# A decoder layer on eight cores: k and v projected early, k spread into a buffer of its own, weight loads issued by ScalarE, low halves made by VectorE

## The chip, the cores and the metric

The kernel runs on the 8 cores of one Trainium2 chip. Each core computes two of the 16 sequences, all with the same program and without talking to each other. The metric is the device time of the slowest core in microseconds.

The engines are named as the profile names them: PE is TensorE, DVE VectorE, ACT ScalarE, POOL GpSimd, SP SyncE; PEld is TensorE's weight load, and SPq or ACTq an engine's instruction queue.

## The reference

x is (16, 256, 512). Three residual blocks follow, each ending in a LayerNorm:

```
x = LN(x + traj(x, G))        # G: 256 guidance vectors of 512
x = LN(x + xattn(x, ctx))     # 16 heads of 32, causal; heads by reshape(B, 16, 256, 32), no transpose
x = LN(x + ffn(x))            # w1 (2048, 512), depthwise conv of 3 taps along the sequence, silu, w2
```

traj takes the differences of neighbouring positions, normalises them, weighs them by position in a window of 8 and by tanh of their length, and blends each with a softmax mix of the guidance vectors. xattn has q from x and k, v from ctx, each with a bias. In ffn weights are ternary (rounded over their mean absolute value) and activations are rounded to 8 bits per row.

Because heads are cut by a plain reshape, head h of q, k and v is positions 16h to 16h+15 of the projected rows, cut into 32-wide pieces: a projection has to be spread by DMA before attention can use it.

## The kernel before, in words

The work of every engine is an order written out by hand; engines meet only through semaphores. The batches of a core are 0 and 1 (b, a, c or f in the code). Precision is kept by pairs of fp16 halves: a value's high half is a cast made by ACT, its low half the difference, and a product is three matmuls (SPLITS).

*Weights.* 17 pieces of 1 MB pass through three buffers (rawb, RAW = 3), in the order of the list `pieces`. The first three are Wv, Wk, Wq ("split"), then w2 four times and w1 four times for their absolute means ("mean", "both"), Wp ("wp"), then w1 and w2 again where the buffer has been reused ("quant"). `stage(k)` issues the load of piece k once the buffer's last user is done; it is SP that runs it (L344). `prepare(k)` on ACT makes the high half or the absolute mean; POOL's `split_low` (L586) and `ctx_low` (L593) make the low halves of weights and context. When all eight means are there, PE sums them over partitions (`weight_sums`) and DVE makes the scales (`weight_scales`); `quantise` then is one step on ACT (L672) and one on DVE (L1038) per piece.

*Prologue.* The guidance vectors are squared (ACT, L860), normalised and transposed; batch by batch the differences (DVE, L1077) are transposed and multiplied with them (PE, L1461), DVE finds the shift (L1110 to L1112), ACT takes exp, `own_low` (DVE, L1131) and its kin prepare the window sums, PE makes them (`traj_window`, `traj_sum`), and `traj_norm` (ACT, L684) writes x1. The projections are "units" of one PSUM bank each, in the order of the list UNITS: `proj_v`, `proj_qk("k", ...)`, `proj_x1T` (transposes of x1) and `proj_qk("q", ...)`. ACT makes the high part of each result (`proj_high`, `v_copy`), DVE the low one (`proj_low`).

*Spreading.* `shuffle_k(b)` and `shuffle_q(b)` issue 12 DMAs of 64 KB each on SP (L379), from qkn into kx and qx, with runs of 64 bytes. v goes through memory: `store_v` (L357), then, once that has landed, `shuffle_v` with 8 DMAs (L364). kx and qx are views of `work`, the room of the trajectory's arrays, so `shuffle_k` also waits for that batch's x1 (a_x1). Wp is spread by 12 DMAs (`spread_wp`), and the attention's output by 12 a batch (`spread_out`, L404). All stand in one list on SP, with the weight loads between them.

*Attention.* Eight units u of four heads, four units a batch. Per unit PE makes three banks of scores (`att_scores`), DVE their row maxima (`att_max`, L1179), PE transposes the maxima, ACT and DVE write them as two halves (`att_rowmax`, `att_maxlow`), PE makes the transposed scores less the maxima (`att_shifted`), ACT takes exp (`att_exp`, L780), PE multiplies with v and with ones (`att_values`, L1644), and DVE divides (`att_norm`, L1191 and L1193). `att_out` (ACT) and `att_low` (POOL, L539) write the halves of the result through `by_positions` and `as_positions`, which here read neighbouring elements and write with a step of 16. The first scores of a batch wait for its k and q to have landed. q of batch 1 is projected inside the attention. `out_proj` multiplies with Wp.

*Feed-forward.* After `mid_norm` the rows are rounded to integers, transposed, and `ffn_up` (L1695) makes 16 tiles of hidden channels a batch. ACT takes the centre tap (`up_centre`), DVE the side taps (`up_sides`, L1233), ACT silu; DVE takes the maxima over channels (`hid_max`, L1242), DVE and POOL the products with the row's scale (`hid_mult`, L1259 and L547), ACT widens (`hid_wide`), and `ffn_down` and the last LayerNorm follow.

## Time and profile before

| | us |
|---|---|
| median of 3 runs (264.44 to 266.28) | 265.73 |
| the profiled execution | 263.81 |
| its span, first to last instruction, slowest core (core 2) | 262.0 |
| spans of the eight cores | 254.2 to 262.0 |
| busy in the span: PE, DVE, ACT, POOL | 182.0, 169.2, 148.8, 62.6 |
| mean granted TensorE clock of the cores, share of full speed | 0.861 to 0.885 |

The span and every row are those of the slowest core in the profiled execution; the median belongs to runs without a profile. The busy time of an engine is not its share of the end: it says only what the engine did somewhere.

### The profile page before, as it was taken

The numbers are of one execution on the slowest core, as the hardware profiler recorded it, in microseconds if no ns is written. First come the engines' busy times: TensorE is split into PE (matmuls) and PEld (weight loads), VectorE is DVE, ScalarE is ACT, GpSimd is POOL, SyncE is SP. The second block draws the span as 40 slices with busy tenths as digits, with TensorE's granted clock in tenths as the row PEclk, the third lists the DMA queues.
The fourth block names the chain that finished last, engine by engine and source line by source line (L and its number), as shares of the span: only waits on it lengthen the run. The fifth ranks groups of instructions, "written<-read, shape, count | busy, mean of one in ns | idle before, by whom it ended". The sixth has DMA issues, their size and how long they took to land.

```text
span 262.0 us, 3646 instructions; the slowest of 8 cores (254.2 to 262.0 us)
## 1 busy us (share of the span) xinstructions
PE 182.0 (69%) x1340; PEld 118.3 (45%) x1340; DVE 169.2 (65%) x283; ACT 148.8 (57%) x211; POOL 62.6 (24%) x70
## 2 busy tenths in 40 slices
PE   0449569999708599913989697369986559509880
PEld 0437134875405486501556254246764448403430
DVE  0698997555002497811586418975898789998872
ACT  2558378969136466440263077875867446718372
POOL 6217752661000000630021015320020000160522
PEclk9999959999956689975799899858997799956996
DMA  5999575997897528476763596036000000000013
GB/s 147 284 295 305 165 230 163 218 320 101 96 278 86 86 71 232 57 92 85 142 150 83 159 272 256 0 83 199 0 3 0 0 0 3 1 0 0 0 40 120
DMA packets 75669, 31.57 MB, mean 120 GB/s; under 512 B 60354, under 2 KB 66562, under 8 KB 75012
## 3 DMA queue, kind: packets, MB, share of 16 engines
q1 hardware_dynamic: 75652, 31.34, 48.9%
q8 instruction: 10, 0.16, 0.3%
q14 instruction: 7, 0.06, 0.1%
HBM read 22.95 MB, written 2.10 MB: 96 GB/s over the span
## 4 chain that ended last, share of the span: by engine, by line
SPq 28%; DVE 22%; PE 20%; ACT 11%; DMA 9%; issue 7%; POOL 2%; ACTq 0%; DVEq 0%; POOLq 0%
SPq L379 18%; SPq L404 6%; DVE parts L1242 6%; DVE work L1233 3%; DMA ident<-in_c_ident 3%; PE ps_y L1695 3%; DMA rawb<-in_w1T 3%; DVE parts L1259 3%; SPq L364 2%; ACT q8a L650 2%; DMA rawb<-in_w2T 2%; PE ps_o L1644 2%; PE ps_x L1714 2%; DVE work L1131 2%; ACT parts L639 2%
## 5 line engine op out<-in xcount | busy, mean ns | idle before, releaser
L1179 DVE TENSOR_REDUCE nmax<-ps_x 128x2 f32<-128x512 f32 (+1 forms) x24 | 16.0, 687 | 17.8 <-PE ps_x L1572 14.0
L1695 PE MATMUL ps_f<-ctxb,w 128*128 128x256 f16 x128 | 19.1, 319 | 5.9 <-DVE work L1233 3.4
L539 POOL TENSOR_TENSOR parts<-qkn,parts 128x256 f16<-128x256 f32 x8 | 10.8, 1416 | 48.0 <-ACT parts L639 48.0
L650 ACT ACTIVATE q8a<-rawb 128x2048 int8<-128x2048 f32 x8 | 15.3, 1908 | 11.3 <-DMA rawb<-in_w1T 11.1
L672 ACT ACTIVATE q8a<-rawb,wsc 128x2048 int8<-128x2048 f32 x8 | 16.0, 1999 | 8.3 <-DMA rawb<-in_w1T 6.0
L493 POOL TENSOR_TENSOR sm<-sm,halves 128x1 f32<-128x1 f32 (+1 forms) x14 | 8.8, 627 | 45.4 <-DVE sm L1071 41.0
L1695 PEld LDWEIGHTS ps_f<-ctxb,w 128*128 128x128 fp8e4 x128 | 14.2, 113 | 10.5 <-DVE work L1233 4.0
L547 POOL TENSOR_TENSOR work<-work,rows 128x1024 f32<-128x1024 f32 x3 | 8.1, 2700 | 44.6 <-ACT rows L639 44.6
L586 POOL TENSOR_TENSOR wv<-rawb,wv 128x2048 f16<-128x2048 f32 x2 | 8.2, 4075 | 42.9 <-ACT wv L639 42.9
L780 ACT ACTIVATE qkn<-ps_y 128x512 f32<-128x512 f32 x12 | 7.1, 594 | 19.5 <-PE ps_y L1613 18.1
L1242 DVE TENSOR_REDUCE parts<-work 128x256 f32<-128x3072 f32 (+1 forms) x4 | 14.7, 3668 | 3.6 <-ACT work L835 3.6
L1191 DVE RECIPROCAL qkn<-ps_o 128x256 f32<-128x256 f32 x8 | 14.0, 1755 | 4.3 <-PE ps_o L1644 4.2
L1714 PE MATMUL ps_f<-w,work 128*128 128x512 fp8e4 x32 | 9.1, 442 | 9.7 <-ACT work L639 9.7
L1233 DVE SCALAR_TENSOR_TENSOR work<-ps_f,taps,work 128x255 f32<-128x255 f32 x32 | 13.8, 478 | 2.2 <-ACT work L828 1.9
L1168 DVE SCALAR_TENSOR_TENSOR qkn<-ps_f,bkc,qkn 128x256 f16<-128x256 f32 x4 | 1.8, 480 | 19.3 <-ACT qkn L759 19.3
L639 ACT ACTIVATE work<-parts 128x1024 bf16<-128x1024 int8 x8 | 8.5, 1057 | 10.1 <-DVE parts L1259 9.9
L1541 PE MATMUL ps_f<-parts,wk 128*128 128x256 f16 x48 | 8.1, 346 | 7.7 <-ACT ctxb L639 7.7
L1569 PE MATMUL ps_x<-maskc,identb 128*128 128x512 bf16 x8 | 3.7, 462 | 13.6 <-issue 13.6
L1038 DVE TENSOR_SCALAR w<-q8a 128x2048 fp8e4<-128x2048 int8 x8 | 10.7, 1358 | 2.5 <-ACT q8a L672 2.5
L835 ACT ACTIVATE work<-work 128x1024 f32<-128x1024 f32 x8 | 8.4, 1054 | 5.9 <-DVE work L1233 5.9
L780 ACT ACTIVATE pt<-ps_y 128x512 f32<-128x512 f32 x12 | 7.9, 669 | 6.8 <-PE ps_y L1613 5.5
L828 ACT ACTIVATE work<-ps_f,cbc,taps 128x256 f32<-128x256 f32 x16 | 8.0, 560 | 6.4 <-PE ps_f L1695 6.3
(247 smaller groups left out, 492.5 us busy)
## 6 DMA issues: line engine op xcount, KB each, us to landing
rawb<-in_w2T SPq DMA_DIRECT2D x8, 1024.0 KB, 7.8
rawb<-in_w1T SPq DMA_DIRECT2D x5, 1024.0 KB, 10.8
work<-qkn SPq DMA_DIRECT2D x48, 64.0 KB, 2.4
wp<-wv SPq DMA_DIRECT2D x12, 128.0 KB, 2.3
ox<-parts SPq DMA_DIRECT2D x24, 64.0 KB, 2.1
xin<-in_x SPq DMA_DIRECT2D x2, 512.0 KB, 7.4
work<-in_xn SPq DMA_DIRECT2D x2, 512.0 KB, 8.4
ctxb<-in_ctxT SPq DMA_DIRECT2D x2, 512.0 KB, 12.9
```

The lines of the kernel that those rows point to most:

```text
L379: sp.dma_start(dst[32 * r:32 * r + 32, :, 32 * c:32 * c + 32], src[32 * c:32 * c + 32, part].rearrange("p g t i -> p g (t i)")).then_inc(l ...
L404: sp.dma_start(ox[32 * r:32 * r + 32].rearrange("p (u g) s -> p u g s", g=4)[:, :, g], osp[b][32 * g:32 * g + 32, part].rearrange("p u i c ...
L639: return act.activation(dst, src, ACT.Copy, scale=scale)
L650: act.activation(q8[m % 2], raw[k % RAW], ACT.Abs, accum_out=msum[:, 4 * (kind[-1] == "2") + i:4 * (kind[-1] == "2") + i + 1]).then_inc(pr ...
L672: act.activation(q8[m % 2], raw[k % RAW], ACT.Identity, scale=wsc[:, s:s + 1]).then_inc(prep_q8, 1)
L780: act.activation(pt[u % 2][:, s], ps_y[:, (3 * u + s) % 2], ACT.Exp, scale=HEAD_SCALE).then_inc(d_e, 1)
L1179: dve.tensor_reduce(dst, ps_x[:, (3 * u + s) % 2].rearrange("p (g k) -> p g k", g=heads), AX.X, ALU.max).then_inc(d_mx, 1)
L1191: dve.reciprocal(on[u % 2], ps_o[:, S:2 * S]).then_inc(d_ri, 1)
L1233: last = stt(dst, src, taps[:, ht, tap:tap + 1], dst, ALU.mult, ALU.add)
L1242: dve.tensor_reduce(hm[c][:, half], h[c][:, groups].rearrange("p t s -> p s t"), AX.X, ALU.max, apply_absolute_value=True).then_inc(f_mx[c ...
L1695: last = mm(banks[j % len(banks)][:, i * S:(i + 1) * S], w1[:, kt, ht * P:(ht + 1) * P], xqT[c][:, part, kt], start=(kt, part) == (0, 0), ...
L1714: last = mm(ps_c[f][:, t], hq[f][:, ht, t * P:(t + 1) * P], w2[:, ht], start=ht == 0, stop=ht == HT - 1)
```

## The change

k, not v, is the first piece and the first unit; k of both batches and v of both come before x1 and q. kx is a tensor of its own (`keys`), so the wait for x1 goes; `diag`, used at the end, becomes a view of it. Wp is the sixth piece instead of the twelfth, which moves the four loads of w1 from pieces 7 to 10 to pieces 8 to 11. `stage` moves to ACT's list, `split_low` and `ctx_low` to DVE's. q of batch 1 is projected ahead of the first scores. `as_positions` and `by_positions` swap their last two dimensions: the output is written in its order and read with a step of 8. The lists of the attention and of the feed-forward part are reordered too: quantising of pieces 9 to 12 happens on both engines during the attention, that of 13 and 14 on ACT before the last exps; in the feed-forward part of DVE, `up_sides(1, 0)` to `(1, 2)` come ahead of `up_sides(0, 7)`, `hid_max(0, 1)` after `up_sides(1, 5)`, and `hid_max(1, 1)` ahead of the first `hid_mult`. POOL's scratch for DMA descriptors is made smaller. The diff, cut to its core:

```diff
+        keys = sb("keys", [P, B, 2048])
+        for b in range(B):
+            kx.append(keys[0:96, b].bitcast(F16).rearrange("p (h q) -> p h q", q=P))
...
-        diag = sb("diag", [P, B, TT, P])
+        diag = keys[:, 0, 0:B * TT * P].rearrange("p (f t q) -> p f t q", f=B, t=TT)
...
         def as_positions(t):
-            return t.rearrange("p (T c i) -> p T c i", T=2, c=C)
+            return t.rearrange("p (T c i) -> p T i c", T=2, c=C)
 
         def by_positions(t):
-            return t.rearrange("p (T i) c -> p T c i", T=2)
+            return t.rearrange("p (T i) c -> p T i c", T=2)
 
         def by_halves(t):
...
-        split_src = [w.rearrange("(t p) n -> p t n", p=P) for w in (WvT, WkT, WqT, WpT)]
-        split_dst = [wv, wk, wq, wv]
+        split_src = [w.rearrange("(t p) n -> p t n", p=P) for w in (WkT, WvT, WqT, WpT)]
+        split_dst = [wk, wv, wq, wv]
         first = 4 - RAW
-        pieces = ([("split", i) for i in range(3)] + [("mean2", i) for i in range(4)]
-                  + [("mean1", i) for i in range(first)] + [("both1", i) for i in range(first, 4)] + [("wp", 0)]
+        pieces = ([("split", i) for i in range(3)] + [("mean2", i) for i in range(2)] + [("wp", 0)]
+                  + [("mean2", i) for i in range(2, 4)]
+                  + [("mean1", i) for i in range(first)] + [("both1", i) for i in range(first, 4)]
                   + [("quant1", i) for i in range(first)] + [("quant2", i) for i in range(4)])
...
-        UNITS = [("v", 0, 0), ("v", 0, 1), ("k", 0, 0), ("k", 0, 1), ("v", 1, 0), ("v", 1, 1),
-                 ("k", 1, 0), ("k", 1, 1), ("x", 0, 0), ("x", 0, 1), ("q", 0, 0), ("q", 0, 1),
-                 ("x", 1, 0), ("x", 1, 1), ("q", 1, 0), ("q", 1, 1)]
-        BANK = [i if b == 1 else (2 if kind in "vk" else 4) + i for kind, b, i in UNITS]
+        UNITS = [(kind, b, i) for kind, b in (("k", 0), ("v", 0), ("k", 1), ("v", 1), ("x", 0), ("q", 0), ("x", 1),
+                                              ("q", 1)) for i in range(2)]
+        BANK = [i + (2 if kind == "k" else 4 if kind == "v" else 0 if b else 2 if kind == "x" else 4)
+                for kind, b, i in UNITS]
         PART = {"k": 0, "x": 2, "q": 4}
...
             def shuffle_k(b):
                 sp.wait_ge(b_lo[b], PART["k"] + 2)
-
-                sp.wait_ge(a_x1[b], 1)
                 shuffle(kx[b], kn[b], (0, 0, 1), k_in[b])
...
+            load_ident()
             load_guides()
             load_x(0)
-            load_ident()
             load_biases()
+            load_ctx(0)
             load_x(1)
-            load_ctx(0)
-            stage(0)
             load_window()
-            stage(1)
+            load_masks()
             load_ctx(1)
+            store_v(0)
+            shuffle_v(0)
+            shuffle_k(0)
             load_taps()
-            stage(2)
-            stage(3)
-            load_masks()
-            stage(4)
-            stage(5)
-            stage(6)
-            stage(7)
-            store_v(0)
-            stage(8)
-            shuffle_k(0)
-            stage(9)
-            stage(10)
+            shuffle_k(1)
             shuffle_q(0)
-            shuffle_v(0)
-            stage(11)
             store_v(1)
-            shuffle_k(1)
             shuffle_q(1)
+            spread_wp()
             shuffle_v(1)
-            spread_wp()
             spread_out(0, 0)
             spread_out(0, 1)
-            stage(12)
-            stage(13)
-            stage(14)
-            stage(15)
             spread_out(1, 0)
             spread_out(1, 1)
-            stage(16)
...
-            def split_low(i):
-
-                k = WP if i == 3 else i
-                pool.wait_ge(prep_hi, i + 1)
-                tt(split_dst[i][:, 1], raw[k % RAW].rearrange("p (t n) -> p t n", t=DT), split_dst[i][:, 0],
-                   ALU.subtract).then_inc(raw_done[k % RAW], 1)
-
-                pool.wait_ge(*piece_done(k))
-
-            def ctx_low(b):
-                pool.wait_ge(b_chi[b], 1)
-                tt(cT[b][:, 1], ctxt[b], cT[b][:, 0], ALU.subtract).then_inc(b_clo[b], 1)
-
-                pool.wait_ge(b_clo[b], 1)
...
-            ctx_low(0)
             lengths(1)
-            split_low(0)
-            split_low(1)
-            split_low(2)
             weights(0)
+            unit_half()
             rstd_traj(0)
+            weights(1)
+            rstd_traj(1)
             ones_ox()
             zero_nmr()
-            weights(1)
-            ctx_low(1)
-            rstd_traj(1)
-            split_low(3)
...
+            def stage(k):
+
+                kind, i = pieces[k]
+                if k >= RAW:
+                    act.wait_ge(*piece_done(k - RAW))
+                dst = raw[k % RAW]
+                if kind in ("split", "wp"):
+                    src, dst = split_src[i if kind == "split" else 3], dst.rearrange("p (t n) -> p t n", t=DT)
+                elif kind[-1] == "1":
+                    src = w1r[:, i, :]
+                else:
+                    src, dst = w2r[:, 4 * i:4 * i + 4, :], dst.rearrange("p (t n) -> p t n", t=4)
+                act.dma_start(dst, src).then_inc(raw_in[k % RAW], 16)
...
+            stage(0)
+            prepare(0)
+            stage(1)
             guide_squares()
             guide_high()
+            ctx_high(0)
+            guide_parts()
+            stage(2)
+            diff_high(0)
             squares(0)
-            guide_parts()
-            diff_high(0)
+            wp_bias_high()
+            squares(1)
+            stage(3)
+            diff_high(1)
             traj_tanh(0)
-            ctx_high(0)
-            squares(1)
-            diff_high(1)
-            prepare(0)
-            own_high(0)
+            proj_high("k", 0, 0)
             prepare(1)
             traj_exp(0)
+            own_high(0)
+            ctx_high(1)
+            stage(4)
             traj_tanh(1)
-            ctx_high(1)
             weights_high(0)
+            own_high(1)
             prepare(2)
+            proj_high("k", 0, 1)
             v_copy(0, 0)
-            own_high(1)
+            prepare(3)
             window_high(0)
+            v_copy(0, 1)
             traj_exp(1)
-            v_copy(0, 1)
+            stage(6)
+            prepare(4)
             weights_high(1)
-            prepare(3)
-            prepare(4)
+            stage(5)
+            proj_high("k", 1, 0)
+            proj_high("k", 1, 1)
+            stage(7)
+            prepare(6)
             window_high(1)
+            v_copy(1, 0)
+            traj_norm(0)
+            stage(9)
+            v_copy(1, 1)
             prepare(5)
-            proj_high("k", 0, 0)
-            traj_norm(0)
-            proj_high("k", 0, 1)
             proj_high("x", 0, 0)
             proj_high("x", 0, 1)
-            prepare(6)
-            wp_bias_high()
+            stage(8)
+            prepare(7)
             proj_high("q", 0, 0)
-            prepare(7)
+            stage(10)
+            traj_norm(1)
             proj_high("q", 0, 1)
             prepare(8)
-            traj_norm(1)
-            v_copy(1, 0)
+            proj_high("x", 1, 0)
+            proj_high("x", 1, 1)
+            stage(11)
             prepare(9)
-            v_copy(1, 1)
             prepare(10)
-            proj_high("k", 1, 0)
-            proj_high("k", 1, 1)
-            proj_high("x", 1, 0)
-            quantise(8)
-            proj_high("x", 1, 1)
+            proj_high("q", 1, 0)
+            proj_high("q", 1, 1)
+            prepare(11)
+            att_rowmax(0)
             quantise(9)
-            quantise(10)
-            proj_high("q", 1, 0)
-            att_rowmax(0)
-            proj_high("q", 1, 1)
+            att_rowmax(1)
             att_exp(0, 0)
...
+            split_low(0)
             guide_norms()
+            guide_low()
             differences(0)
-            guide_low()
             bias_parts()
+            ctx_low(0)
             guide_parts()
+            differences(1)
             diff_low(0)
-            differences(1)
             magnitudes(0)
+            magnitudes(1)
             blends(0)
+            traj_shift(0)
             diff_low(1)
-            traj_shift(0)
             traj_weights(0)
+            coefficients(0)
+            split_low(1)
+            blends(1)
             own_low(0)
-            coefficients(0)
-            magnitudes(1)
             weights_low(0)
-            blends(1)
             traj_shift(1)
             traj_weights(1)
-            window_low(0)
-            coefficients(1)
-            own_low(1)
-            weights_low(1)
-            traj_out(0, 0)
-            traj_out(0, 1)
-            traj_moments(0)
-            window_low(1)
+            ctx_low(1)
             proj_low("k", 0, 0)
             proj_low("k", 0, 1)
+            window_low(0)
+            split_low(2)
+            coefficients(1)
+            traj_out(0, 0)
+            own_low(1)
+            traj_out(0, 1)
+            weights_low(1)
+            traj_moments(0)
+            wp_bias_low()
+            proj_low("k", 1, 0)
+            proj_low("k", 1, 1)
+            window_low(1)
+            traj_out(1, 0)
+            split_low(3)
             proj_low("x", 0, 0)
             proj_low("x", 0, 1)
-            traj_out(1, 0)
             traj_out(1, 1)
+            traj_moments(1)
             proj_low("q", 0, 0)
-            traj_moments(1)
             proj_low("q", 0, 1)
-            proj_low("k", 1, 0)
+            proj_low("x", 1, 0)
+            proj_low("x", 1, 1)
+            proj_low("q", 1, 0)
+            proj_low("q", 1, 1)
             weight_sums()
             weight_scales()
-            proj_low("k", 1, 1)
-            proj_low("x", 1, 0)
             att_max(0, 0)
             att_max(0, 1)
             att_max(0, 2)
-            proj_low("x", 1, 1)
-            quantise(8)
-            quantise(9)
             att_max(1, 0)
-            wp_bias_low()
             att_max(1, 1)
             att_maxlow(0)
-            proj_low("q", 1, 0)
             att_max(1, 2)
-            proj_low("q", 1, 1)
             att_max(2, 0)
             att_max(2, 1)
-            att_maxlow(1)
             att_max(2, 2)
             att_max(3, 0)
+            att_maxlow(1)
...
-                pe.wait_ge(*piece_done(0))
+                pe.wait_ge(*piece_done(1))
...
-                    pe.wait_ge(*piece_done(1))
+                    pe.wait_ge(*piece_done(0))
+                    pe.wait_ge(b_clo[b], 1)
                     w, src = wk, cT[b]
...
-                        pe.wait_ge(*done_of(("k", 0, i)))
+                        pe.wait_ge(*done_of(("x", 0, i)))
...
+            proj_qk("k", 0, 0)
             diff_transposed(1)
             traj_dots(0)
             traj_sums(0)
+            proj_qk("k", 0, 1)
             traj_dots(1)
             proj_v(0, 0)
-            traj_window(0)
             traj_sums(1)
             proj_v(0, 1)
+            traj_window(0)
+            proj_qk("k", 1, 0)
             traj_sum(0, 0)
             traj_sum(0, 1)
+            proj_qk("k", 1, 1)
+            proj_v(1, 0)
             traj_window(1)
-            proj_qk("k", 0, 0)
-            proj_qk("k", 0, 1)
+            proj_v(1, 1)
             traj_sum(1, 0)
             proj_x1T(0, 0)
             proj_x1T(0, 1)
             traj_sum(1, 1)
             proj_qk("q", 0, 0)
             proj_qk("q", 0, 1)
-            proj_v(1, 0)
-            proj_v(1, 1)
-            proj_qk("k", 1, 0)
-            proj_qk("k", 1, 1)
-            weight_sums()
             proj_x1T(1, 0)
+            proj_x1T(1, 1)
+            proj_qk("q", 1, 0)
+            proj_qk("q", 1, 1)
             att_scores(0, 0)
             att_scores(0, 1)
-            proj_x1T(1, 1)
+            weight_sums()
             att_scores(0, 2)
             att_scores(1, 0)
             att_scores(1, 1)
             att_maxT(0)
...
-    nc = bacc.Bacc("TRN2", target_bir_lowering=False, num_devices=1)
+    nc = bacc.Bacc("TRN2", target_bir_lowering=False, num_devices=1, dynamic_dma_scratch_size=2048)
```

## Rows read from the trace of the kernel before

**Rows 1.** The page: its first line, and the chain that ended last.

```profile
span 262.0 us, 3646 instructions; the slowest of 8 cores (254.2 to 262.0 us)
...
SPq 28%; DVE 22%; PE 20%; ACT 11%; DMA 9%; issue 7%; POOL 2%; ACTq 0%; DVEq 0%; POOLq 0%
SPq L379 18%; SPq L404 6%; DVE parts L1242 6%; DVE work L1233 3%; DMA ident<-in_c_ident 3%; PE ps_y L1695 3%; DMA rawb<-in_w1T 3%; DVE parts L1259 3%; SPq L364 2%; ACT q8a L650 2%; DMA rawb<-in_w2T 2%; PE ps_o L1644 2%; PE ps_x L1714 2%; DVE work L1131 2%; ACT parts L639 2%
```

**Rows 2.** Windows by stage: stretch, length, busy us (instructions) by engine, clock, DMA.

```profile
core 2: us, PE busy (x) PEld busy (x) DVE busy (x) ACT busy (x) POOL busy (x), PEclk, DMA share, GB/s
0.00:88.00 88.00, 57.06 (x344) 37.69 (x344) 46.87 (x89) 53.80 (x84) 31.75 (x33) 0.90 0.81 202
88.00:112.00 24.00, 23.93 (x225) 16.25 (x225) 18.80 (x28) 13.89 (x21) 4.08 (x1) 0.88 0.57 117
112.00:122.00 10.00, 0.07 (x2) 0.00 (x0) 0.31 (x1) 2.53 (x3) 2.36 (x2) 0.61 0.75 90
122.00:165.00 43.00, 37.73 (x371) 21.35 (x371) 25.22 (x40) 19.21 (x28) 7.40 (x12) 0.89 0.63 166
165.00:249.00 84.00, 57.84 (x376) 40.79 (x376) 71.20 (x111) 52.83 (x70) 13.12 (x11) 0.84 0.08 23
```

**Rows 3.** SP: durations of L379 (min/median/max ns), then its timeline (start, us).

```profile
L379 SPq DMA_DIRECT2D work<-qkn x48: 586/672/5393, 53.7 to 119.7; - x48
...
53.68 13.58 SPq L379 DMA_DIRECT2D work<-qkn  x12
...
68.49 17.05 SPq L379 DMA_DIRECT2D work<-qkn  x12
85.58 6.30 SPq L364 DMA_DIRECT2D vx<-v_scratch  x8
...
93.20 27.21 SPq L379 DMA_DIRECT2D work<-qkn  x24
```

**Rows 4.** Timeline of PE: start, us, line, operation, idle before it and releaser.

```profile
88.05 0.58 PE L1569 MATMUL ps_x<-maskc,identb 128*128 128x512 bf16 x1 [3.51 <-issue]
...
93.02 5.72 PE L1541 MATMUL ps_f<-parts,wq 128*128 128x256 f16 x48
...
102.62 0.38 PE L1569 MATMUL ps_x<-maskc,identb 128*128 128x512 bf16 x1
...
122.20 0.59 PE L1569 MATMUL ps_x<-maskc,identb 128*128 128x512 bf16 x1 [10.13 <-issue]
...
173.05 6.54 PE L1695 MATMUL ps_f<-ctxb,w 128*128 128x256 f16 x32 [2.42 <-DVE w L1038]
```

**Rows 5.** Timeline of DVE in the prologue, same columns.

```profile
10.98 1.22 DVE L1282 TENSOR_TENSOR guide<-x,guide 128x1024 f16<-128x1024 f32 x1
...
18.83 2.04 DVE L1102 TENSOR_TENSOR mwp<-sm,mwp 128x2 f16<-128x2 f32 x1
...
27.39 5.11 DVE L1131 SCALAR_TENSOR_TENSOR work<-work,sm 128x512 f16<-128x512 f32 x2
...
36.51 3.21 DVE L1112 SCALAR_TENSOR_TENSOR sm<-sm 128x2 f32<-128x2 f32 x1
...
41.43 1.42 DVE L1131 SCALAR_TENSOR_TENSOR work<-work,sm 128x512 f16<-128x512 f32 x2
```

**Rows 6.** Timeline of POOL in the prologue.

```profile
27.22 4.07 POOL L586 TENSOR_TENSOR wk<-rawb,wk 128x2048 f16<-128x2048 f32 x1
```

**Rows 7.** Timeline of ACT: guidance, v's second copy, a weight mean, an attention output.

```profile
6.19 0.63 ACT L860 ACTIVATE work<-x 128x512 f32<-128x512 f32 x1 [4.19 <-DMA x<-in_G]
...
41.28 0.60 ACT L639 ACTIVATE ctxb<-ps_y 128x512 f32<-128x512 f32 x1 [0.32 <-PE ps_y L1525]
...
75.59 1.91 ACT L650 ACTIVATE q8a<-rawb 128x2048 int8<-128x2048 f32 x1 [9.30 <-DMA rawb<-in_w1T]
...
163.15 1.35 ACT L639 ACTIVATE parts<-qkn 128x256 f16<-128x256 f32 x1
```

**Rows 8.** DMA issues by destination and source: count, KB each, us to landing.

```profile
v_scratch<-ctxb SPq DMA_DIRECT2D x2, 512.0 KB, 10.8
```

209 lines of the change are left out of this document (105 added, 104 removed).

## The prediction

> **What bounds the kernel now.** I read the page first. In the chain that ended last, the largest owner is not a compute engine: 28% of the span is SP's queue, 18% of it at L379, the line that issues the 48 small DMAs spreading k and q by heads [rows 1]. Next I cut the span into stages with the table of windows. Before 88 us (the prologue: trajectory attention, the k, v and q projections of batch 0, weight preparation) no compute engine is full: PE 57.1, DVE 46.9, ACT 53.8 and POOL 31.8 of 88 us, but the DMA engines are 0.81 busy. From 88 to 112 PE is full (23.9 of 24), from 112 to 122 it does 0.07 us, then it has 37.7 of 43. From 165 to 249 DVE has 71.2 of 84 us: the feed-forward part is DVE's [rows 2].
>
> SP's timeline says why. The twelve k DMAs of batch 0 take 13.58 us to issue from 53.68, the twelve q DMAs 17.05 from 68.49, v's eight 6.30 from 85.58, and the 24 of k and q of batch 1 27.21, ending at 120.4. One alone costs 0.672 (median), about 0.715 with the gap to the next one's start, so 60 us of issue include some 23 us of stalls, and they stand where 1 MB weight loads issued from the same queue are in flight [rows 3]. PE's timeline shows the cost: the first scores of batch 1 start at 122.20 after 10.13 us of idleness, and inside the attention PE spends 5.72 us on q of batch 1 at 93.02 [rows 4]. k of batch 1 is late for two reasons in the code: its place behind k and q of batch 0 in every list, and kx sharing the room of the trajectory's arrays.
>
> **The change part by part.** I add up against the profiled execution, 263.81 us with a span of 262.0 on the slowest core; the median of the runs shown is 265.73, 1.9 above.
>
> *Batch 1's wait and projections.* After the change both k shuffles are issued before q's of batch 0, and only twelve DMAs (8.6 us bare) lie between q's batch 0 and q's batch 1. Batch 1's q lands some 9 to 12 us after batch 0's, while PE works 20 us on the scores and values of batch 0. So the 10.1 us of idleness go. The q projection of batch 1 (5.7) and the last x1 transposes (1.1) move from inside the attention to ahead of it, where PE has 31 us free in 88 [rows 2]: 6.8 off. After the idleness PE is granted the lower clock: the 512-column mask matmul takes 0.59 at 122.20 against 0.38 at 102.62, and it lasts to about 128 [rows 4]. Some 2 us go with it. What is late next there? From 88 to 165 PE has 61.7 us of work, 55 without those 6.8; DVE has 44.3 [rows 2], and the edit takes as much low-half work from it there as it adds quantising (two steps of 1.2). So PE stays the bound. Sum: −18.9 us.
>
> *Feed-forward part.* PE's first up-projection at 173.05 has waited 2.42 us for DVE's quantising of w1 [rows 4]; w1 is now quantised during the attention. I take 1.7, since the transposes of x stand just ahead. DVE is idle 12.8 us between 165 and 249 [rows 2]; the new order lets it take up_sides of batch 1 where it waited for a silu, and both maxima before the products. I take 3, bounded by 0 and 9 (several of its waits are real dependencies); a worse order could also cost 2. Sum: −4.7 us. The attention output's reads and writes: one copy by ACT takes 1.35 us [rows 7] and POOL's much the same; with contiguous writes they cost between 0.4 and 1.35. ACT has room in that stage and other PE work covers the batch-0 output, so I count 0 (at most 1.5).
>
> *What the prologue pays.* This decides where the attention starts (88.05 now [rows 4]).
> - Head: ACT now waits for WkT before squaring the guidance vectors. That starts at 6.19 now [rows 7]. WkT (1 MB) shares the DMA engines with the identity, the guidance vectors and x of batch 0, so it lands after 1.6 to 2.1 MB; at the 250 GB/s that 202 at a share of 0.81 makes [rows 2], and 2 for the way, at 8 to 10.5 us, and its high half takes 1.9: the trajectory starts 4 to 6 us later. I take 5.
> - DVE gets four low halves of weights and two of the context. It does 1024 elements in 1.22 us (10.98), POOL a 2048 one in 4.07 [rows 5, 6]. So 4 x 2.44 + 2 x 1.22 = 12.2 us more on DVE, 7.3 of it before v of batch 0. In return POOL's long reads leave DVE alone: while POOL works at 27.22, two DVE operations take 5.11 us that take 1.42 at 41.43; a two-element one takes 3.21, another 2.04 at 18.83 [rows 5, 6]. With a second one of some 3 us that is about 11 us back. Net about 0, −4 before v.
> - PE does k of batch 0 (5.4 us) ahead of v; partly covered. So v of batch 0, copied by 41.9 now [rows 7], is copied at about 46 (43 to 50).
> - SP then stores v and waits for its landing before it may issue anything else. The stores took 10.8 us to land in the median of two, with weight loads around [rows 8]; I take 8 (2.7 to 11). So at 54.5 SP starts its bare work: 8 x 0.67 for v, 36 x 0.715 for k of both batches and q of batch 0, 1 for the taps: 32.1, to 86.6. Of the stalls I keep 5 of the 13.6 now in the two batch-0 shuffles: the weight loads are in ACT's own queue, but share the engines. Landing 2.5 (now the first scores come 2.5 after the end of q's issue at 85.54). The scores start at 94, 6 us later than now (bounds −6 and +15).
> - Compute as the other limit: trajectory of batch 0 out some 8 us later than now, k no longer between it and q, q of batch 0 ready near 76, when SP is still issuing k of batch 1; q of batch 1 and the last weight mean (DVE's scale stands ahead of its first row maximum) near 87 to 90. These lie under the 94, which is why SP sets it.
> - ACT issues 17 loads. SP needed 0.35 to 1.2 us each. Eleven or twelve fall before the attention, 6 to 8 us, against 34 us in which ACT is idle there [rows 2], 9.3 of them in one wait at 75.59 for w1, whose load stood behind the k shuffle [rows 7]. Counted at 0 unless they stall (third rival).
> - The smaller scratch makes room for keys, no time.
>
> Sum: 263.8 + 6 − 18.9 − 4.7 = 246.2; with half of the distance to the median, 247.
>
> **The rivals.** *DMA-bound prologue.* The engines do 0.81 x 88 = 71 us of work before 88 [rows 2]. The change puts k of batch 1 (8.6 us at 0.75, as between 112 and 122), Wp and a v store (1.5 MB, 6 us) ahead as well: 84 us. At a share of 0.95 that ends at 88, but at today's 0.81 at 103. Then the scores start 15 later: 263.8 + 15 − 23.6 = 255. For it: the share is 0.81 already, idle gaps notwithstanding. Against: SP's queue, which made the gaps, is relieved of the loads. The Trainium skill, DMA: Bandwidth & Descriptors, section "Issuing engines are not separate DMA queues", states that DMAs started by several engines interleave on the same 16 DMA engines and only the issuing time is saved. By that rule moving the loads to ACT shortens no transfer, and this rival gets the more weight.
>
> *Short prologue.* If v's store lands in 3 us and SP no longer stalls, the scores start at 84 (POOL's contention gone, PE denser), q of batch 0 permitting: 263.8 − 4 − 23.6 = 236. For it: 10 of the stalls' 13.6 us are beside loads in SP's own queue. Against: q of batch 0 needs the trajectory, which starts later.
>
> *ACT as issuer (slower than before).* SP's 23 us of stalls came beside five loads (pieces 7 to 11 in its list) and half a MB of v, 4.3 per MB [rows 3]. If the queue is held per load and ACT is the one that stands, eleven loads cost it 47 us, in front of copies that PE and DVE wait for; half of its 34 idle us cover 17. The scores start 30 us late: 263.8 + 30 − 23.6 = 270. It decides from 23.6 us of delay, or 3.7 us a load. For it: prepare and stage waits now block the engine that also makes every high half. Against: SP's loads themselves took 0.35 to 1.2; it was the small DMAs that stalled, and those stay on SP.
>
> *The change does not do what it says:* SP is the bound again because k and q of batch 1 still wait for v; the delay eats everything to within 1%: the same mechanism as the first rival with 20 us or more.
>
> **How the numbers follow.** Forecast 0.50 (its own range 240 to 253), DMA-bound 0.18 (255), short 0.19 (236), ACT as issuer 0.08 (270), no change 0.05. The first three are faster by over 1% (under 263.1): 0.87. Within 1%, which is about what a measurement can tell here: 0.05. Slower: 0.08. A range from 233 to 261 leaves out the last two cases and a little of the short one.
>
> **What would show it.** Scores of batch 1 without an idle of PE ahead; scores of batch 0 at 94 on the slowest core (84, 103 and 118 are the rivals); no projection between the first and last scores; DVE's 512-element trajectory operations at 1.4 for two; SP's shuffles of 12 under 11 us; v's store landing in 8; ACT's waits on weights no larger in sum; the stretch from the last attention values to the end, 97 us now, at about 93. I am wrong if the attention starts later than 108, if ACT stands in a DMA issue for microseconds, or if the feed-forward part grows.

## The result and the profile after

The changed kernel takes 268.75 us (median of 4 runs, 267.86 to 272.08) against 265.72 before on the same chip; the ratio is 1.011, 95% interval 1.006 to 1.016. Some executions, of whatever kernel, come out slower, and the ratios here and below leave these out, so that a ratio and its medians can seem to disagree. The change was forecast to be 7% faster and is 1% slower. The profiled execution took 268.37 us. The page, its first line, the traffic of the two DMA queues (q1 is SP's, q10 ACT's) and the chain that ended last:

```profile
span 266.2 us, 3644 instructions; the slowest of 8 cores (261.3 to 266.2 us)
...
q1 hardware_dynamic: 68596, 13.52, 26.4%
q10 hardware_dynamic: 7056, 17.83, 22.1%
...
PE 37%; SPq 27%; DVE 17%; DMA 8%; ACT 7%; issue 4%; POOL 0%; ACTq 0%; DVEq 0%; POOLq 0%
```

SP's queue still owns 27% of the chain, against 28% in [rows 1]: the weight loads have left it and it is no lighter. SP's timeline says where it goes:

```profile
46.29 0.38 SPq L346 DMA_DIRECT2D v_scratch<-ctxb  x1
55.28 10.97 SPq L353 DMA_DIRECT2D vx<-v_scratch  x8
66.30 20.60 SPq L368 DMA_DIRECT2D keys<-qkn  x12
...
88.12 8.44 SPq L368 DMA_DIRECT2D keys<-qkn  x12
96.61 8.53 SPq L368 DMA_DIRECT2D work<-qkn  x12
105.19 0.66 SPq L346 DMA_DIRECT2D v_scratch<-ctxb  x1
105.89 9.36 SPq L368 DMA_DIRECT2D work<-qkn  x12
115.30 9.54 SPq L362 DMA_DIRECT2D wp<-wv  x12
124.88 12.94 SPq L353 DMA_DIRECT2D vx<-v_scratch  x8
```

Twelve DMAs that take 8.4 us at 88 take 20.6 at 66, and v's eight take 10.97 where 5.4 is bare: 17.6 us of stalls (5.6, and 12.0 over the forecast's bare 8.6) before batch 0 has its k. The loads that ACT issues are in flight just then; its own queue goes through them in 0.33 to 0.37 us each. The windows (columns as in [rows 2]):

```profile
0.00:88.00 88.00, 61.34 (x394) 41.89 (x394) 49.40 (x98) 54.77 (x88) 19.58 (x29) 0.96 0.79 210
88.00:107.00 19.00, 0.00 (x0) 0.00 (x0) 0.16 (x1) 0.83 (x2) 0.00 (x0) 0.56 0.76 97
107.00:112.00 5.00, 3.62 (x19) 2.36 (x20) 2.34 (x6) 0.00 (x0) 0.00 (x0) 0.50 0.86 140
112.00:122.00 10.00, 10.00 (x99) 6.20 (x98) 8.45 (x14) 6.45 (x8) 0.00 (x0) 0.90 0.81 149
122.00:165.00 43.00, 38.80 (x350) 21.69 (x349) 29.63 (x40) 23.11 (x34) 6.13 (x9) 0.84 0.58 141
165.00:249.00 84.00, 59.01 (x437) 42.34 (x437) 68.89 (x115) 50.77 (x74) 13.14 (x15) 0.80 0.08 23
```

The row 88 to 107 is the picture of this change: no compute engine works, the DMA engines are 0.76 busy and move 97 GB/s, the rate of SP's 64-byte runs. All projections are done by 88 and wait for the list of spreads. PE's timeline:

```profile
107.13 0.59 PE L1571 MATMUL ps_x<-maskc,identb 128*128 128x512 bf16 x1 [21.06 <-issue]
...
142.43 1.51 PE L1646 MATMUL ps_o<-pt,vx 128*32 128x256 f32 x16 [2.22 <-DMA vx<-v_scratch]
...
145.53 0.63 PE L1571 MATMUL ps_x<-maskc,identb 128*128 128x512 bf16 x1
```

The first scores start at 107.13 (103.4 to 109.6 on the eight cores) against 88.05 in [rows 4], after 21 us of idleness. The 10.13 us ahead of batch 1's scores are gone as meant, but on this core batch 1's v is the next one late: 2.22 us of wait at 142.43, and the lower clock for some 13 us after it. On the seven others (core 3 waits for both) PE waits 2.1 to 5.0 us for batch 0's spread attention output (ox) ahead of the output projection; the longest, on core 0:

```profile
154.57 7.66 PE L1665 MATMUL ps_f<-wp,ox 128*128 128x512 f16 x25 [5.04 <-DMA ox<-parts]
```

In stages, on the slowest core before and after: start of the scores 88.05, 107.13 (+19.1); attention, up to the end of the last values, 76.8, 65.7 (−11.1); from there to the end 97.2, 93.4 (−3.8). Sum +4.2, from a span of 262.0 to 266.2. By the medians over the eight cores the three differences are +19.1, −8.8 and −6.1.

### The profile page after: what moved, and what is told of

It reads as the page before. It is cut to its first block, busy times and chain, and to the rows that moved or that the text cites. A ratio compares the mean times of both kernels' runs of the same rounds, so it can differ in the third digit from the quotient of the medians.

```text
span 266.2 us, 3644 instructions; the slowest of 8 cores (261.3 to 266.2 us)
## 1 busy us (share of the span) xinstructions
PE 182.7 (69%) x1340; PEld 118.8 (45%) x1340; DVE 169.1 (64%) x289; ACT 143.9 (54%) x211; POOL 43.9 (16%) x64
## 4 chain that ended last, share of the span: by engine, by line
PE 37%; SPq 27%; DVE 17%; DMA 8%; ACT 7%; issue 4%; POOL 0%; ACTq 0%; DVEq 0%; POOLq 0%
SPq L368 16%; DVE work L1228 6%; DMA ctxb<-in_ctxT 6%; PE ps_y L1543 5%; SPq L353 5%; PE ps_f L1697 4%; PE ps_f L1716 3%; SPq L362 3%; DVE parts L1237 3%; PE ps_x L1665 3%; PE ps_o L1646 2%; PE ps_x L1716 2%; PE ps_x L1697 2%; PE ps_o L1523 2%; PE ps_z L1523 2%
## 5 line engine op out<-in xcount | busy, mean ns | idle before, releaser
L463 POOL TENSOR_TENSOR sm<-sm,halves 128x1 f32<-128x1 f32 (+1 forms) x14 | 12.9, 922 | 72.2 <-DVE sm L1066 61.1
L509 POOL TENSOR_TENSOR parts<-qkn,parts 128x256 f16<-128x256 f32 x8 | 7.6, 961 | 86.3 <-ACT parts L588 86.2
L1697 PE MATMUL ps_f<-ctxb,w 128*128 128x256 f16 x128 | 17.3, 298 | 6.6 <-DVE work L1228 3.9
L588 ACT ACTIVATE nmr<-ps_z 4x256 bf16<-4x256 f32 x8 | 2.9, 366 | 34.5 <-PE ps_z L1591 34.5
L1697 PEld LDWEIGHTS ps_f<-ctxb,w 128*128 128x128 fp8e4 x128 | 13.2, 107 | 10.6 <-DVE work L1228 5.0
L1543 PE MATMUL ps_y<-parts,wk 128*128 128x256 f16 x96 | 13.6, 309 | 2.6 <-DVE parts L1031 2.6
L1543 PEld LDWEIGHTS ps_y<-parts,wk 128*128 128x128 f16 x96 | 10.5, 110 | 5.3 <-issue 3.0
L1727 PE MATMUL ps_o<-ident,x 128*128 128x128 f32 x4 | 1.1, 428 | 16.2 <-DVE x L1273 16.2
L1571 PEld LDWEIGHTS ps_x<-maskc,identb 128*128 128x128 bf16 x8 | 0.8, 106 | 21.9 <-issue 21.3
```

Of the source, the lines that this page charges most:

```text
L463: return tt(dst, src, halves[:, e * TT:e * TT + src.shape[1]], ALU.pow)
L1543: last = mm(bank[:, n * S:(n + 1) * S], w[:, l, kt, ft * P:(ft + 1) * P], src[:, r, kt], start=(kt, m) == (0, 0), stop=(kt, m) == (DT - 1, 2))
L1697: last = mm(banks[j % len(banks)][:, i * S:(i + 1) * S], w1[:, kt, ht * P:(ht + 1) * P], xqT[c][:, part, kt], start=(kt, part) == (0, 0), ...
```

## The experiments

The theory after the first look: 1 MB loads in flight on ACT's queue slow the 64-byte-run DMAs of SP's queue, and the change has put more of them beside the spreads that the attention waits for. Rows are of a run's slowest core unless the text names another. The first four ran beside a median of 264.95 before, the next four beside 263.61, the ninth and tenth beside 266.28, the last two beside 266.74.

**1. k ahead of v.** Does the order among the spreads matter, k needing no trip through memory?

```diff
             store_v(0)
-            shuffle_v(0)
             shuffle_k(0)
+            shuffle_v(0)
             load_taps()
```

> The changed kernel with one move in SP's list: the k shuffle of batch 0 stands between the store of v and the shuffle that reads it back. Queue theory: the first scores (107.13 us on the slowest core) come when SP has issued, one after the other, v's spread, k of batch 0, k of batch 1 and q of batch 0; SP stands still from 46.67 to 55.28 for v's store to land, with k of batch 0 ready at 45.0. With the move that wait is covered, so the first scores come 7 to 9 us earlier, near 99, and the time falls by as much, from 268.7 to 260 to 262. Rival (the 16 DMA engines are the bound: shares of 0.97 and 0.96 from 55 to 77): the same bytes take the same time in any order, the first scores move by under 3 us and the time stays above 266.

267.23 us, ratio 1.014 (1.004 to 1.025). SP, then PE:

```profile
45.91 37.83 SPq L368 DMA_DIRECT2D keys<-qkn  x12
83.78 5.26 SPq L353 DMA_DIRECT2D vx<-v_scratch  x8
```
```profile
109.46 0.59 PE L1571 MATMUL ps_x<-maskc,identb 128*128 128x512 bf16 x1 [24.56 <-issue]
```

The twelve k DMAs started 20 us sooner and ended only 3 sooner: 37.83 us, as long as the loads lasted. Then v had its 5.26. The rival held: the order inside the congested stretch is worth nothing.

**2. The loads for the means cut to an eighth.** This kernel leaves out seven eighths of the data of the eight w1 and w2 pieces loaded for the absolute means; every instruction stays.

```diff
+                if kind[:-1] in ("mean", "both"):
+                    if kind[-1] == "1":
+                        src, dst = src[:, 0:256], dst[:, 0:256]
+                    else:
+                        src, dst = src[:, 0:1, 0:256], dst[:, 0:1, 0:256]
                 act.dma_start(dst, src).then_inc(raw_in[k % RAW], 16)
```

> The changed kernel with the weight loads that only serve the mean absolute values (four of w2, four of w1) cut to an eighth or less of their 1 MB; the means are then taken over what the buffers hold, so this part of the computation is left out, with every instruction kept. Theory: v's eight issues of 10.97 us and the twelve of k of batch 0 of 20.60 us are long because 1 MB loads from ACT's queue are in the engines at the same time; without them they take 5.4 and 8.6 us as they do later (8.44, 8.53), v's store lands in about 3 us instead of 9, and the first scores come 17 to 24 us earlier, at 83 to 90, where q of batch 0 (ready at 75) and the projections of batch 1 (87) stand next; time 245 to 251. Rival (the stall belongs to the first small DMAs that write the new buffer or read memory back, not to the loads): k of batch 0 keeps over 17 us and the time stays above 262.

251.39 us, ratio 0.953 (0.944 to 0.963). SP, then PE:

```profile
47.41 9.32 SPq L353 DMA_DIRECT2D vx<-v_scratch  x8
56.78 11.83 SPq L368 DMA_DIRECT2D keys<-qkn  x12
```
```profile
90.89 0.59 PE L1576 MATMUL ps_x<-maskc,identb 128*128 128x512 bf16 x1 [7.66 <-issue]
```

Stored at 44.20, v has landed by 47.41, in 3.2 us instead of 9.0; k takes 11.83 instead of 20.60; the scores start at 90.89. With the bytes gone and the instructions kept, 17 us come back in the time as well. This carries the theory: it is the data of the loads, not their issuing and not the engines' work.

**3. Batch 1's v ahead of Wp**, since PE waits for it at 142.43.

```diff
             shuffle_q(1)
+            shuffle_v(1)
             spread_wp()
-            shuffle_v(1)
```

> The changed kernel with v of batch 1 spread before Wp instead of after it. Theory: the attention lost time a second time because v of batch 1 is last in SP's list (issued to 137.8); PE waited for it at 142.43, 2.22 us idle, and ran at the lower granted clock from there to 155 (1.51 us for the sixteen value products against 0.86). With v 9 us earlier, both go: 3 to 7 us off, 262 to 266. Rival: Wp, now later, or DVE takes its place, and the time stays within 1 us of 268.7.

269.13 us, ratio 1.017 (1.005 to 1.028). The wait for vx is gone and another stands further on:

```profile
155.79 8.68 PE L1665 MATMUL ps_f<-wp,ox 128*128 128x512 f16 x32 [4.16 <-DMA ox<-parts]
```

The output projection waits 4.16 us for the spread attention output. The rival held. In the changed kernel's trace only cores 3 and 6 had waited over 0.5 us for v, while seven cores waited for ox already (2.1 to 5.0 us); now all eight do, for 3.6 to 5.9.

**4. The low halves back on POOL**, alone.

```diff
+            split_low(0)
             guide_lengths()
             all_ones()
+            ctx_low(0)
...
-            split_low(0)
             guide_norms()
             guide_low()
             differences(0)
             bias_parts()
-            ctx_low(0)
```

> The changed kernel with the low halves of weights and context made by POOL again (4.07 and 2.13 us each there, 2.29 and 1.22 on DVE). Theory (SP's queue sets the start): only the moment at which v of batch 0 is ready counts, since SP takes v first; POOL makes Wv's low half about 2 us later and its reads hold DVE up (5.11 for 1.42 before the change), so v comes 2 to 5 us later and the time grows by as much: 270 to 274. Rival: the DVE instructions are what made the changed kernel slow, and giving them back makes it faster than 267.

273.75 us, ratio 1.036 (1.028 to 1.044): this part of the change is worth some 5 us by itself. PE's row for batch 1's q projection starts at 87.02, where it starts at 78.17 with the change, v is stored at 49.17 instead of 46.29, and the scores start at 111.42. The run also brings DVE's long operations back:

```profile
39.02 3.29 DVE L1132 SCALAR_TENSOR_TENSOR work<-work,sm 128x512 f16<-128x512 f32 x2
```

**5. w1's four loads, means, scales and first quantising moved into the attention.** The three first loads are then issued after the exps of unit 0's second bank.

```diff
             att_rowmax(1)
             att_exp(0, 0)
             att_exp(0, 1)
+            stage(8)
+            stage(9)
+            stage(10)
             att_rowmax(2)
...
             att_rowmax(3)
+            prepare(8)
+            stage(11)
```

> The changed kernel, with the whole computation, but the four loads of w1 that serve its means are issued by ACT after the first exps of the attention instead of before it (between 58 and 76 us now), with their means, the scales and the first quantising steps moved into the attention behind them. Theory (in the prologue small DMAs only advance when the loads of ACT's own queue are through; SP's list then sets the start): with 4 MB less before 88 us, k of batch 0 takes 8.6 to 12 us to issue instead of 20.6 and the first scores come at 90 to 95 instead of 107; the attention gets up to 3 us longer by the work moved into it; time 253 to 259. Rival (the loads only change places: they starve q of batch 1, v of batch 1 and Wp in the attention by the same 13 us): time over 265.

268.7 us, ratio 1.002 (0.995 to 1.008). The slowest core, core 3, and below it core 2:

```profile
93.17 0.59 PE L1571 MATMUL ps_x<-maskc,identb 128*128 128x512 bf16 x1 [11.86 <-issue]
...
117.79 0.58 PE L1571 MATMUL ps_x<-maskc,identb 128*128 128x512 bf16 x1 [13.51 <-issue]
```
```profile
89.20 0.58 PE L1571 MATMUL ps_x<-maskc,identb 128*128 128x512 bf16 x1 [9.53 <-issue]
```

The start fell by 14 us, as the theory said. But on core 3 ACT issued the loads at 101.36, 1.0 us before SP had issued the last DMA of batch 1's q (102.40), and PE then idled 13.51 us ahead of that batch's scores. Core 2 issued them at 97.39, 0.14 us after that last DMA (97.25), had no second wait, and its span is 250.2 against 267.8. So it is on all eight: cores 1, 3, 5 and 7 issued the loads 0.2 to 2.2 us before the last DMA and waited 10.5 to 13.5 us, cores 0, 2, 4 and 6 issued them 0.1 to 0.9 us after it and did not wait. On the first four the rival was right: the same delay in another place.

**6. The fifth with k ahead of v and batch 1's v ahead of Wp.**

```diff
             store_v(0)
-            shuffle_v(0)
             shuffle_k(0)
+            shuffle_v(0)
...
             shuffle_q(1)
+            shuffle_v(1)
             spread_wp()
-            shuffle_v(1)
```

> As the run with w1's loads later, with SP's list also changed: k of batch 0 between the store of v and the shuffle that reads it, and v of batch 1 before Wp. Theory: k first alone brought nothing (37.83 us for the twelve k DMAs) because the loads held the engines till 84; without half of them the wait for v's store (3 to 9 us) is now covered and comes off: 2 to 6 us under the run without it, 249 to 255. Rival (the engines are still the bound): within 1.5 us of the other.

270.51 us (265.97 to 271.41); no ratio. On the slowest core, core 2, the scores started at 92.83 and batch 1's waited 13.22 us again; core 5 waited 9.09 us. These are the two cores where the loads went out ahead of the last q DMA; core 4, where they went out 0.06 us behind it, waited 3.11, and the five others under 1.5. Nothing here is faster than the fifth, so that the order of the spreads brought no gain that four executions can show.

**7. The loads back in SP's list**, between the spreads, all else as changed. Does issuing from ACT do the harm?

```diff
             store_v(0)
+            stage(6)
+            stage(5)
             shuffle_v(0)
+            stage(7)
             shuffle_k(0)
+            stage(9)
+            stage(8)
             load_taps()
             shuffle_k(1)
+            stage(10)
```

> The changed kernel with the weight loads issued by SP again, between its shuffles (pieces 6 and 5 behind the store of v, 7 behind v's spread, 9 and 8 behind k of batch 0, 10 behind k of batch 1, 11 behind q of batch 0). Theory: in one queue a load holds the small DMAs up for one load's time only and cannot run ahead of them, so k of batch 0 takes 10 to 15 us instead of 20.6 and the first scores come at 95 to 102, though ACT waits longer for its means; time 257 to 266. Rival (which queue issues is of no weight, only the megabytes before the attention are): first scores at 105 to 110 and time within 2 us of 268.7.

274.89 us, ratio 1.048 (1.044 to 1.053). Every spread shares the stalls now:

```profile
50.65 11.38 SPq L367 DMA_DIRECT2D vx<-v_scratch  x8
...
62.72 15.89 SPq L382 DMA_DIRECT2D keys<-qkn  x12
...
81.79 15.30 SPq L382 DMA_DIRECT2D keys<-qkn  x12
...
97.83 13.20 SPq L382 DMA_DIRECT2D work<-qkn  x12
```

Against 5.3 and 8.4 bare the four rows hold some 25 us of stalls, more than with ACT as the issuer (17.6), and the scores start at 115.21, on the other seven cores at 103.7 to 109.5, as in the changed kernel. So ACT's queue is not the cause. The time is some 6 us longer for another reason too: w1's means come later, and on all eight cores PE waits 3.1 to 5.8 us for the weight scales inside the attention:

```profile
119.97 0.59 PE L1736 MATMUL ps_o<-wsc,onesf 128*128 128x2 f32 x2 [3.11 <-DVE wsc L1041]
```

Both expectations missed: 257 to 266, and within 2 us of 268.7. The Trainium skill, DMA: Bandwidth & Descriptors, section "Issuing engines are not separate DMA queues", says that another issuing engine saves only the time of initiating. The trace agrees for the spreads: v's eight and batch 0's twelve for k take 31.57 us with the loads on ACT and 27.27 with them on SP, all four rows together 48.5 and 55.8.

**8. The attention output written with a step and read contiguously**, as before the change.

```diff
-            return t.rearrange("p (T c i) -> p T i c", T=2, c=C)
+            return t.rearrange("p (T c i) -> p T c i", T=2, c=C)
...
-            return t.rearrange("p (T i) c -> p T i c", T=2)
+            return t.rearrange("p (T i) c -> p T c i", T=2)
```

> The changed kernel with the attention output written with a step of 16 and read in order again. Theory: the copy of ACT (0.66 us now) goes back to 1.35 and POOL's (0.81) to 1.30; PE's work or SP's queue covers seven of eight units, so the time grows by 0 to 1.5 us. Rival: the 9 us of ACT and POOL lie on the path and the time grows by 3 us or more.

270.32 us, ratio 1.031 (1.026 to 1.036). ACT's copy takes 1.34 us again, against 0.66 with the change. Against the changed kernel (268.75 in another session) it is 1.6 us, which the difference of 2 us between the two medians of before makes uncertain; by the ratios (1.031 against 1.011 and, later, 1.017) it is 4 to 5 us, the rival's 3 or more. The trace shows a part: on all eight cores PE waits 1.84 to 1.87 us for an exp of ACT behind two of the copies, where it waits 0.82 with the change. The reads with a step did no harm, and some of these copies are on the path.

**9. The fifth, but the loads wait for batch 1's q.** ACT issues w1's first three loads behind a wait for that landing, and the means follow. Against the fifth:

```diff
             att_exp(0, 1)
-            stage(8)
-            stage(9)
-            stage(10)
...
             att_rowmax(3)
-            prepare(8)
-            stage(11)
+            act.wait_ge(q_in[1], QK_IN)
+            stage(8)
+            stage(9)
+            stage(10)
```

> The changed kernel with the feed-forward weights loaded, averaged and quantised inside attention as in e5_w1_later, but ScalarE now waits for batch 1's q parts to have landed before it issues the first three 1 MB loads (e5 issued them at 97 to 101 and then 9.5 to 18 us were lost before batch 1's scores). Theory (a 1 MB load in flight on ScalarE's queue is what holds back the spreads on SP's queue, wherever it is put, so it must be put where no spread is awaited): batch 0's first scores at 89 to 96 on all cores, the idle time of PE before batch 1's scores under 4 us on every core, all eight spans within 4 us of each other at 249 to 254, profiled time 252 to 257 us, ratio to before 0.95 to 0.97. Rival A (batch 1's q spread is late by itself, by the cores' sharing of the memory, with no load on the queue): PE still idles 8 us or more there on the slowest core, 260 to 268 us. Rival B (the averages of w1 now come too late and the feed-forward waits for its scales): the first quantising waits 4 us or more, up_sides or up_centre start late, 258 to 264 us.

262.2 us (259.62 to 272.12), ratio 0.998 (0.992 to 1.004). The median is 6.5 below the fifth's, but the ratios (0.998 and 1.002) can't be told apart, and it is no faster than before. SP and PE of core 3:

```profile
54.47 8.64 SPq L353 DMA_DIRECT2D vx<-v_scratch  x8
63.15 8.40 SPq L368 DMA_DIRECT2D keys<-qkn  x12
...
111.03 17.08 SPq L353 DMA_DIRECT2D vx<-v_scratch  x8
```
```profile
93.14 0.58 PE L1572 MATMUL ps_x<-maskc,identb 128*128 128x512 bf16 x1 [11.26 <-issue]
...
131.16 1.51 PE L1647 MATMUL ps_o<-pt,vx 128*32 128x256 f32 x16 [3.82 <-DMA vx<-v_scratch]
```

On all eight cores the scores start between 88.0 and 93.3, and none idles over 2 us ahead of batch 1's. k takes its bare 8.40. The loads, issued at 109.62, meet batch 1's v instead: 17.08 us for eight DMAs, and a wait of 3.82. Neither rival's wait is there. The forecast of 252 to 257 was too low for that wait and for the work that moved into the attention: on seven cores PE also waits 1.8 to 3.1 us for exps that ACT makes behind its means of w1, and on all eight 2.8 to 3.9 for DVE ahead of the last values. From the first scores to the last values this core takes 73.9 us, against 65.7 in the changed kernel's slowest.

**10. The ninth with batch 1's q straight behind batch 0's.**

```diff
-            load_taps()
             shuffle_k(1)
             shuffle_q(0)
-            store_v(1)
             shuffle_q(1)
+            load_taps()
+            store_v(1)
             spread_wp()
```

> e9_w1_after_q with batch 1's q spread issued straight behind batch 0's, ahead of the taps' loads and the store of batch 1's v, which follow it. Theory (what batch 1's q waits for is its queue): its last transfer is issued about 2 us earlier (0.7 for the store, 1.1 for the taps) and PE's idle time before batch 1's scores falls by as much; v of batch 1 is stored 9 us later and still lands before its first use at about 125; 1 to 2 us faster than e9. Rival (it is not on the path in e9, or v of batch 1 becomes late behind the spread of Wp): same as e9 within 1 us, or 2 us or more slower with a wait for vx at batch 1's first values.

261.38 us (257.78 to 265.16), ratio 0.990 (0.985 to 0.996): 1% faster than the kernel before, and some 2.6% than the changed one (0.990 by 1.017, the ratio of the twelfth run). From the ninth it can't be told apart. The wait for vx stays (4.28).

**11. The ninth with batch 1's v ahead of Wp**, so that Wp meets the loads; the taps go last.

```diff
-            load_taps()
             shuffle_k(1)
...
             shuffle_q(1)
-            spread_wp()
             shuffle_v(1)
+            spread_wp()
+            load_taps()
```

**12. The changed kernel again**, beside it.

> e9_w1_after_q with batch 1's v spread ahead of Wp's and the taps last on SP, so that the v spread is issued before ScalarE's w1 loads go out at about 109, and Wp's spread meets them instead. In e9 and e10 the v spread, behind Wp's, took 17 to 19 us beside those loads and PE waited 3.8 to 4.3 us for vx. Theory (whichever spread lies beside the loads is the one that stalls, and Wp's is the one that can afford it, being awaited only at the output projection near 145): v's spread takes 6 to 8 us, the wait for vx is gone, Wp's takes 15 to 19 us and lands by 130, the batches' attention output is spread from about 128 as before; 2 to 4 us faster than e9, 257 to 260 us, ratio to before about 0.975. Rival (as in e3: what is spread later, Wp or the attention output, becomes the wait): PE waits 3 us or more for ox or wp at the output projection, within 1 us of e9.

> The changed kernel as it stands, timed again beside e11_w1_after_q_v1_before_wp on one chip, so that the two can be compared directly. Both theories: 267 to 270 us, batch 0's first scores at 103 to 110 on all cores.

The eleventh: 265.56 us (261.07 to 268.42), ratio 0.992 (0.987 to 0.997). The twelfth: 269.77 us, ratio 1.017 (1.008 to 1.025), scores from 103.8 to 108.9 on the eight cores. Of the eleventh, SP, then PE:

```profile
65.27 20.27 SPq L368 DMA_DIRECT2D keys<-qkn  x24
85.58 8.38 SPq L368 DMA_DIRECT2D work<-qkn  x12
...
103.93 7.45 SPq L353 DMA_DIRECT2D vx<-v_scratch  x8
```
```profile
96.02 0.59 PE L1572 MATMUL ps_x<-maskc,identb 128*128 128x512 bf16 x1 [11.57 <-issue]
...
123.94 0.58 PE L1623 MATMUL ps_y<-nmr,selc 64*128 64x128 bf16 x4 [4.32 <-ACT qkn L743]
...
151.46 8.81 PE L1666 MATMUL ps_f<-wp,ox 128*128 128x512 f16 x32 [2.36 <-DMA ox<-parts]
```

v's spread fell from 17.08 to 7.45 and its wait is gone, but the hoped 257 to 260 didn't come: PE waits 2.36 for ox at the output projection (1.7 us or more on three cores), and longer, 4.32 (1.9 to 4.5 on the eight), for an exp that ACT makes behind a mean of w1, which itself waited 3.65 for its load. It beats the kernel before too; its ratio can't be told from the tenth's.

## Why the prediction was wrong

The forecast was 246.2 against a profiled 268.4, 22.2 us apart: 13.1 before the scores, 7.8 in the attention, 0.9 after it, and 0.4 outside the span. By its terms:

- **The step that failed: the stalls kept beside the spreads.** The text kept "5 of the 13.6 now in the two batch-0 shuffles: the weight loads are in ACT's own queue, but share the engines." Measured: 17.6 us in v's and batch 0's k spreads. This is 12.6 of the 13.1 us by which the scores started later than 94. The second run takes the bytes away and the start falls to 90.9; the ninth moves four loads and it falls to 93.1. The text had the number that was needed, in a rival: 4.3 us per MB in flight. Five loads were issued between 54 and 77, so that price gives about 21; I had tied it to the queue that issues, for which the rows gave no reason, and the seventh run refutes.
- **A second term, the attention: 11.1 less and not 18.9.** The wait of 10.1 and the projections left it as forecast, and batch 1's q was not late. The text asked "What is late next there?" and answered with PE's and DVE's sums of work. The runs answer with the next transfer, the spread of batch 0's attention output, for which seven cores wait 2.1 to 5.0 us ahead of the output projection. Core 6, the slowest, is the exception: v of batch 1 made it wait 2.22, and its clock then stayed low:

```profile
113.00:142.00 29.00, 25.50 (x292) 15.15 (x290) 25.43 (x34) 20.25 (x29) 4.14 (x4) 0.97 0.89 194
142.00:155.00 13.00, 12.57 (x93) 6.23 (x97) 5.66 (x7) 2.76 (x5) 0.00 (x0) 0.50 0.48 141
```

  From 142 to 155 PE is full at a granted clock of 0.50, 1.2 GHz, and a mask matmul takes 0.63 instead of 0.38. From those values to the output projection core 6 needs 13.3 us and finds ox landed; the six cores that waited under 0.5 us for v need 8.3 at 1.00 and then wait 3.4 to 5.0 for ox. So the low clock took 5 us, most of which the wait for ox would have taken. The third run agrees: without the wait for v every core waits for ox. Another wait is new on all eight cores, 2.45 to 2.78 us for DVE ahead of the last values, where PE waited 1.00 for ACT before.

  The text took 2 us off for a half-clock stretch that would go. Before, PE worked two stretches of the attention at 0.50, 5 us each (from 88.05 and 122.20). Afterwards core 6 again works two: 5.6 us of work from 107.13, after 21 us of idleness, and 12.6 from 142.43.
- **Feed-forward: −3.8 against −4.7, near in sum and not in its terms.** From the last values to the first up-projection the time fell from 8.2 to 4.8 us, 3.4 where 1.7 was counted: the 2.42 of waiting for DVE's quantising is gone, and 2.70 for ACT stands there. The rest fell by 0.3 where 3 was counted for DVE's new order, and DVE's idle time behind the last values did not fall (18.9 and 19.3 us). The two misses cancelled, which is luck. (By the medians over the eight cores the two parts fell by 4.2 and 2.2.)
- **Head and compute.** The guidance vectors are squared at 11.62 (forecast 5 later than 6.19: measured 5.4); v is copied at 46.3 (46); its store lands in 9.0 (8). The contention of DVE with POOL is gone, as read from rows 5 and 6: two of its 512-element operations take 1.42 us, the two-element one 0.16. With the low halves back on POOL (fourth run) the two take 3.29, beside a POOL operation of 2.57 at 39.20. Q of batch 0 is ready by 75 (76), batch 1's by 88 (87 to 90). ACT never stands in a DMA issue. The SP list without stalls was right as well: 8.4 to 8.5 for twelve. One reading was loose: the 48 spreads of k and q took 57.8 us of issue, not 60; the 23 of stalls are right.

```profile
11.62 0.61 ACT L823 ACTIVATE work<-x 128x512 f32<-128x512 f32 x1
```
```profile
38.84 1.42 DVE L1126 SCALAR_TENSOR_TENSOR work<-work,sm 128x512 f16<-128x512 f32 x2
41.68 0.16 DVE L1107 SCALAR_TENSOR_TENSOR sm<-sm 128x2 f32<-128x2 f32 x1
```

- **The rivals.** The DMA-bound prologue came nearest: it had 84 us of engine work before the scores at a share of 0.81, so a start at 103; measured are 0.79 x 88 + 0.76 x 19 = 84.0 us and a start at 107. It deserved the forecast's place. Its time of 255 was still wrong, since it took the full −23.6 behind the start. The slower side came from the wrong mechanism: "ACT as issuer" gave 270, but ACT didn't stall. The range of 233 to 261 excluded the case in which the bounds of start (+15) and a smaller gain meet: 263.8 + 15 − 14.9 = 264. It treated the gains behind the start as certain.

What stays open: whether the loads slow the spreads in the engines' shared queues or in the memory behind them. The fifth and sixth runs favour the queues, as a spread whose last DMA had been issued just ahead of three loads was not held up by them; but neither that nor a spread with longer runs was tried by itself. In the second run v's eight and k's twelve still took 9.32 and 11.83, 7.4 over bare. Wp's full MB and three of the cut loads went out beside them, 1.4 MB, which at 3.5 to 4.3 us each would be 4.8 to 5.9 of it, an estimate. That a wait causes the low clock behind it is read from traces; how long the clock stays low differs too much between cores for a price (see below).

## What to carry to other kernels

Price small-run DMAs by what is in flight, whoever issued it: here some 3.5 to 4.3 us for each MB loaded beside them (17.6 us by five loads in the changed kernel, 23 by five and a half before). Moving the loads to another queue frees the sequencer and no transfer; a load helps when it is placed where nothing with small runs is awaited, and a wait on the landing of the last spread does that. Here that moved the start of the scores from 107 to 93 us and yet made the kernel at best 1% faster than before, because the loads met the next spread and the means of w1 held up the exps. When a list of transfers is reordered so that one wait goes, price the next item in the list, and write down the range with that gain missing as well.

## What the runs showed of the hardware

- Loads of 1 MB on one queue stretch twelve 64 KB DMAs of 64-byte runs on another from 8.4 us to 20.6, and to 37.8 where they began among the loads; a 512 KB store to memory from 3.2 to 9.0 us.
- Three loads issued 0.2 to 2.2 us ahead of a spread's last DMA were followed by 10.5 to 13.5 us of waiting for that spread; issued 0.1 to 0.9 us behind it, by none (fifth run, four cores each).
- With nothing but such spreads in flight the DMA engines are 0.76 busy at 97 GB/s; with loads among them 0.96 at 241 (66 to 77 us). So with the spreads alone the engines are four fifths as busy, for two fifths of the bytes.
- ACT's copy with a step in its float reads took 0.66 us, the one with a step in its half-precision writes 1.34 (eighth run); POOL's went from 1.42 to 0.96 on the mean.
- A wait of 2.22 us in PE's stream was followed by 13 us at 1.2 GHz, with PE full (core 6); one of 1.99 on core 3 of the same execution by 9.4 us at a mean of 0.82. The same instructions took 8.3 us where the clock stayed at 1.00.
